# Attention's state products and state-query products in four tiles of 32 output channels

## The edit

The output of a state product was 128 by 128, of which only the 8 by 8 blocks of each head survive the mask. Now each state product is made of four products, one for each group of four heads (32 channels): 32 columns of `ktok` are stationary, the 32 own columns of `vx` move, and the result goes to 32 partitions and 32 columns of PSUM. `make_state` reads the compact 128 by 32 result, repeats it four times along the free axis, and multiplies it by `headbd` into the same 128 by 128 state. The product of a state with the queries is made of four as well, each with 32 columns of the state stationary and all 64 query columns moving.

```diff
+GW = D // G
...
 def make_state(t, par, s):
     dve.wait_ge(a_state_ps, t * 2 + s + 1)
-    v.tensor_tensor(state[par][:, s], by_seq[s][:, 0:PRIOR * D].rearrange("p (k n) -> p k n", k=PRIOR),
-                    headbd[:].unsqueeze(1).to_broadcast([P, PRIOR, P]), ALU.mult).then_inc(a_state, 1)
+    own = by_seq[s][:, 0:PRIOR * GW].rearrange("p (k n) -> p k n", k=PRIOR)
+    v.tensor_tensor(state[par][:, s].rearrange("p k (g n) -> p k g n", g=G), own.unsqueeze(2).to_broadcast([P, PRIOR, G, GW]),
+                    headbd[:].rearrange("p (g n) -> p g n", g=G).unsqueeze(1).to_broadcast([P, PRIOR, G, GW]),
+                    ALU.mult).then_inc(a_state, 1)
...
 def product(k, b, rows, **kw):
-    moving = own_heads(vx[par], 2 * s + b).rearrange("p j g e -> p g j e")[0:rows]
-    out = by_seq[s][:, k * D:(k + 1) * D].rearrange("p (g j e) -> p g j e", g=G, j=J)
-    return mm(out, ktok[0:rows, s, b, :], moving, **kw)
+    for g in range(G):
+        own = slice(g * GW, (g + 1) * GW)
+        last = mm(by_seq[s][own, k * GW:(k + 1) * GW].rearrange("p (j e) -> p j e", j=J), ktok[0:rows, s, b, own],
+                  own_heads(vx[par], 2 * s + b)[0:rows, :, g, :], **kw)
+    return last
...
 pe.wait_ge(a_state, t * 2 + b // 2 + 1)
-mm(ps_num[c][:, out], state[par][:, b // 2, prior[c], :], qT[par][:, b * P + c * C:b * P + (c + 1) * C],
-   start=True, stop=False, skip_group_check=True)
+for g in range(G):
+    own = slice(g * GW, (g + 1) * GW)
+    mm(ps_num[c][own, out], state[par][:, b // 2, prior[c], own], qT[par][:, b * P + c * C:b * P + (c + 1) * C],
+       start=True, stop=False, skip_group_check=True)
```

## The computation

```python
# x: (32, 256, 128) float32
qkv = layernorm(x) @ wqkv
q, k, v = relu(q), relu(k), v                 # split into 16 heads of 8
kv = cumsum(k[..., :, None] * v[..., None, :], axis=tokens)
num = einsum('bhnd,bhnde->bhne', q, kv)
den = einsum('bhnd,bhnd->bhn', q, cumsum(k, axis=tokens))[..., None] + 1e-5
x = x + layernorm((num / den) @ wo)
x = x + layernorm(moe_4_layers(layernorm(x)))  # router, top 2 of 4, gelu, 128 -> 512 -> 128
```

## Where the time went without the edit

| | before |
|---|---|
| median of three runs | 1565.96 us |
| profiled execution, span | 1567.2 us |
| TensorE busy, whole span | 1402.8 us (90%) |
| VectorE busy, whole span | 1247.6 us (80%) |
| ScalarE busy, whole span | 1012.2 us (65%) |
| GpSimd busy, whole span | 1072.3 us (68%) |

### Its profile

How to read it: one execution, slowest core, us unless ns; L and a number is a source line. 1 busy time by engine, 2 the same in 40 slices (tenths; PEclk the granted TensorE clock), 3 DMA queues, 4 the chain that set the end, 5 groups by cost and what they waited for, 6 DMA issues and landing times.

```text
span 1567.2 us, 36962 instructions
## 1 busy us (share of the span) xinstructions
PE 1402.8 (90%) x11037; PEld 1099.1 (70%) x11037; DVE 1247.6 (80%) x3763; ACT 1012.2 (65%) x1643; POOL 1072.3 (68%) x1871
## 2 busy tenths in 40 slices
PE   6999999998689999999899999989999998878991
PEld 4666666566567877777787777868777876766770
DVE  6988778888369888798888879888788998766782
ACT  4444344452367777777677777767777787877881
POOL 2256556676787777487677747767785778888666
PEclk9998798998699999999999999999999999998995
DMA  7974565641667876666787766678776767865642
GB/s 282 400 266 138 214 253 192 242 169 32 155 193 220 258 226 207 188 193 184 211 254 225 222 182 200 191 202 256 214 226 186 213 186 204 207 184 141 179 103 20
DMA packets 181108, 314.10 MB, mean 200 GB/s; under 512 B 37568, under 2 KB 117808, under 8 KB 180528
## 3 DMA queue, kind: packets, MB, share of 16 engines
q1 hardware_dynamic: 159408, 288.27, 58.9%
q0 software_dynamic: 21504, 23.48, 6.3%
HBM read 205.20 MB, written 113.72 MB: 203 GB/s over the span
## 4 chain that ended last, share of the span: by engine, by line
PE 38%; DVE 13%; issue 12%; POOL 7%; ACT 4%; DMA 0%; POOLq 0%; DVEq 0%; ACTq 0%
PE ps_h L1838 5%; PE ps_h L1840 5%; PE ps_h L1839 5%; PE ps_y L1852 5%; PE ps_y L1854 5%; PE ps_y L1853 5%; PE ps_q L1871 5%; POOL out_dram L1330 2%; PE ps_t L1825 2%; DVE row L1543 2%; DVE hl L1480 2%; DVE pbn L1486 1%; ACT hh L1412 1%; DVE row L1517 1%; POOL xh L1292 1%
## 5 line engine op out<-in xcount | busy, mean ns | idle before, releaser
L1406 ACT ACTIVATE hg<-ps_h,bb 128x512 f32<-128x512 f32 x592 | 394.3, 683 | 247.6 <-PE ps_h L1840 246.3
L1480 DVE TENSOR_TENSOR hl<-hg,hh 128x1024 fp32r<-128x1024 f32 x296 | 364.4, 1231 | 109.1 <-ACT hh L1412 108.3
L1412 ACT ACTIVATE hh<-hg 128x1024 fp32r<-128x1024 f32 x296 | 313.4, 1059 | 8.0 <-PE ps_y L1854 1.9
L1321 POOL DMA_INDIRECT regions<-nrow,posi x192 | 230.1, 1198 | 84.6 <-issue 45.7
L1838 PE MATMUL ps_h<-xTh,w1b 128*128 128x512 f32 x592 | 258.8, 437 | 1.5 <-DVE xTl L1496 1.4
L1840 PE MATMUL ps_h<-xTh,w1b 128*128 128x512 f32 x592 | 237.7, 402 | 0.0
L1852 PE MATMUL ps_y<-hh,w2b 128*128 128x512 f32 x592 | 237.3, 401 | 0.0
L1839 PE MATMUL ps_h<-xTl,w1b 128*128 128x512 f32 x592 | 236.8, 400 | 0.0
L1854 PE MATMUL ps_y<-hh,w2b 128*128 128x512 f32 x592 | 235.0, 397 | 0.0
L1853 PE MATMUL ps_y<-hl,w2b 128*128 128x512 f32 x592 | 234.4, 396 | 0.0
L1292 POOL TENSOR_SCALAR xh<-row,prs,pnmr 128x128 f32<-128x128 f32 x336 | 223.6, 696 | 5.4
(11 more groups left out here) (280 smaller groups left out, 2633.2 us busy)
## 6 DMA issues: line engine op xcount, KB each, us to landing
w1b<-w_split SPq DMA_DIRECT2D x148, 512.0 KB, 4.2
w2b<-w_split SPq DMA_DIRECT2D x148, 512.0 KB, 4.6
regions<-zero SPq DMA_DIRECT2D x14, 4326.0 KB, 24.3
row<-regions SPq DMA_DIRECT2D x84, 294.0 KB, 4.2
w_split<-wst SPq DMA_DIRECT2D x32, 512.0 KB, 4.9
wr<-in_L_ffn_w_dram SPq DMA_DIRECT2D x32, 256.0 KB, 4.8
regions<-regions SPq DMA_DIRECT2D x24, 294.0 KB, 4.2
x<-in_L_attn_x_dram SPq DMA_DIRECT2D x16, 256.0 KB, 3.4
```

Source lines behind the costliest of these rows:

```text
L1321: g.indirect_dma_start(out=regions[layer % 2], out_offset=bass.IndirectOffsetOnAxis(ap=posi[r % 2][:, b:b + 1], axis=0), in_=nrow[r % 2][: ...
L1406: a.activation(hg[c // 2 % PAIRS][:, c % 2 * TILE:(c % 2 + 1) * TILE], ps_h[c % BANKS][:], ACT.Gelu, bias=bb[h % BBUFS][:, c % FC:c % FC + ...
L1412: a.activation(hh[j % PAIRS][:], hg[j % PAIRS][:], ACT.Identity).then_inc(hi, 1)
L1480: v.tensor_tensor(hl[n][:], hg[n][:], hh[n][:].bitcast(F32), ALU.subtract).then_inc(lo, 1)
```

## Timing with the edit

Run time went up by 2.1%.

The change made the kernel slower. It takes 1603.62 us (median of 4 runs, 1595.54 to 1605.96) against 1567.55 us before in the same session; the ratio is 1.0211, with a 95% interval of 1.0178 to 1.0244. The profiled execution spans 1593.5 us against 1567.2 us, so 26.3 us of the loss can be read from the two traces.

A forecast was written before the change was run, and what follows sets the result against it. It took TensorE to bound attention, with VectorE's slack limiting the gain: 2.5 to 3.3 us less a tile, 40 to 52 us over 16 tiles, 60 to 65% kept, 30 us, giving 1535 us, from 1519 to 1553 us.

The forecast's parts named there:

- attention is held mostly by TensorE: Attention, 150 to 200 us: TensorE is busy for 47.92 us, VectorE for 39.70 us, so TensorE mostly sets the time.
- The fall of the state products from 3.0 us to 1.0 or 1.4 us a tile: State products of a tile: 16 records in 2.98 us become 64 narrow ones at 15.5 to 22 ns each.
- The saving of 0.9 to 1.2 us a tile in the products of states and queries: States with queries, each tile: 12 records in about 2.0 us become 48 narrow ones at 15.5 to 22 ns each.
- the pace: Both narrow product groups: 15.5 to 22 ns a record, the lower figure from the scores' 64 records in 0.99 us.
- The sum: Both product groups: 5.0 us a tile becomes 1.7 to 2.5 us, saving 40 to 52 us over 16 tiles before losses.
- The forecast keeping of 60 to 65% by VectorE's slack: Attention: VectorE's some 4.7 us of slack a tile must be squeezed; 60 to 65% of the gain kept, 30 us.
- The stated way to the slower side: Products over 128 rows don't overlap: 62 ns a record, 1.9 us a tile more, about 1596 us; slower overall 0.05.

## Looking back

### Why the prediction was wrong

It forecast 1535 us (1519 to 1553); the kernel takes 1603.6 us instead of 1567.6. The main cause is that TensorE runs out of instructions, which a DMA queue brings in blocks of 256. The change adds 2,688 instructions for TensorE, 168 a tile, and puts 432 short ones in a row (the 72 records of one numerator, the 64 of the states, the 80 of the next numerator, two instructions each), so that a block is used up in 2 us, while TensorE could go on with the next block only 3.5 to 7.1 us after the start of this one. TensorE's waits that no engine ends rose from 1.3 to 40.9 us, and all 14 of them in the changed kernel are at a block's start. Two kernels with tiny products added to the change show the cause. They differ in 35 tiny products, which shift the blocks by 140 instructions: with a whole block inside each such row of short instructions the time was 1630.1 us, and with none inside it was 1596.3 us.

- **That attention is held mostly by TensorE was right.** New waits of TensorE went through to the end: its idle time rose by 35.6 us, its busy time fell by 5.9 us, and attention ends 29.6 us later.
- **The fall of the state products from 3.0 us to 1.0 or 1.4 us a tile was right.** In a dense stretch their 64 records came at about 19 ns each, 1.2 us in all, and over attention their groups went from 52.2 us to 27.7 us, 1.5 us a tile less. Tiles of 32 channels do run side by side over 128 rows too.
- **The saving of 0.9 to 1.2 us a tile in the products of states and queries was mis-sized.** With them alone changed, their busy time fell from 33.2 to 25.3 us, 0.5 us a tile: 16 records hold the next group off for 0.36 us, where four wide ones took 0.59 us. With the states' 1.5 us the work of the two groups shrank by 2.0 us a tile, 32 us, instead of 40 to 52 us. That alone would not have turned the sign.
- **The step that failed is the pace.** The prediction took 15.5 to 22 ns a record from a stretch of 64 records and used it for all 112 narrow records of a tile, most of which now stand in a row of 216, as if instructions were always there. In the kernel before, the wide state products, 3 us for 32 instructions, had given the next block time to arrive: with them left wide and the queries' products narrow, the waits came to 8.8 us. The sum had no term for the supply of instructions.
- **The clock gives back nothing and takes more.** The sum kept the clock as it was. During or right behind ten of the 11 waits of 1.9 us or more the granted clock fell to the lower level (0.51 over the 6.6 us behind one of them), and the time at that level during attention rose from 53.9 to 115.4 us. Scores and denominators, which the change leaves alone, took 17.4 and 9.4 us more, which is most of the 32 us of work saved; TensorE's busy time fell by only 5.9 us. No run changed the clock without the waits, so its own share of the loss is read from the traces and not tested.
- **The forecast keeping of 60 to 65% by VectorE's slack was beside the point.** TensorE's waits for the division fell from 8.1 to 2.9 us; it was not VectorE that took the gain.
- **The stated way to the slower side came near the time by luck.** It said 1596 us if narrow products over 128 rows cost 62 ns a record. They came at about 19 to 25 ns; the extra time is waiting and half clock.

How long a wait is depends on other DMA traffic. With seven writes of zeros of 4.3 MB each moved out of attention in both kernels, the change costs 12.1 us (1661.25 against 1649.15) instead of 36.1 us. The state products alone in narrow tiles gave 1586.6 us, the queries' products alone 1581.6 us, both beside 1573.3 us: 21.5 us together, so the rest of the 36.1 us comes only with both. What stays open is the last few us of each of these differences: the runs of one kernel lie up to 20 us apart.

### What to carry to other kernels

Count instructions as well as columns when products are cut into tiles: here each record is two instructions, and 256 instructions in 2 us were more than the fetch could bring, while 256 in 5 us and more waited only beside a large write, for up to 2.7 us. Before cutting, look in the timeline for dense stretches of short products and see whether the wide products that are to go are what separates them. A wait of TensorE that begins between two records of one kind and ends with "issue", 1.2 to 1.6 us behind a transfer of the instruction queue, is this; a large write issued at the same time makes it three to four times as long.

### What the runs showed of the hardware

- TensorE's instructions arrive in transfers of 16 KB for 256 instructions (91 transfers for 23,298, 101 for 25,986). In attention the transfer lasts 0.9 to 1.6 us but for a few (up to 2.7 us), 1.1 us in the median. Where TensorE waited for it for 1 us or more, it resumes 1.2 to 1.6 us after the transfer's end, and in no trace did a block start sooner than 1.2 us after it.
- Where a block was used up in about 2 us and TensorE waited, it resumed 3.1 to 3.7 us after that block's first instruction with the DMA engines nearly idle; beside a write of zeros at about 400 GB/s it was 4.8 to 7.2 us, since the transfer starts 2.5 to 4.9 us after that instruction instead of 0.5 to 1.0 us. The same section of the Trainium skill ("Runtime: NRT & Kernel Launch", "Instruction fetch mechanics") calls the cost of crossing a block's boundary mostly hidden. In the kernel before the trace agrees (1.3 us of such waits in attention); in the changed one it doesn't, with 40.9 us, and the measurement decides.
- Tiles of 32 output channels over 128 rows overlap: the state products, half of which use 128 rows and half 64, came at about 19 ns a record, against about 172 ns for a wide one (16 of them start within 2.75 us). The Trainium skill ("TensorEngine Tiling (Array Packing)", section "Tiling Modes") lists four tiles of 128 by 32 that load weights and multiply in parallel; the trace agrees.
